# Attention scores from two float32r parts in the two halves of the PE rows, in place of three bf16 parts

## The chip, the cores and the metric

One Trainium2 chip, all 8 cores, each with its own share of the batch (2 of 16 sequences) and no exchange between them. The metric is the time of one execution on the device in microseconds (us), of the slowest core. Engines are called PE (matrix products; its weight loads are PEld), DVE (vector), ACT (scalar functions), POOL and SP (which issues the DMAs).

## The reference

A chain of blocks over `x` (16, 256, 128), with a context of 1601 rows per sequence: a mixture of experts, then self attention in windows, cross attention that keeps the top 16 scores, an MLP, self attention, cross attention, an MLP, and a last cross attention. Attention has 16 heads of 8 dimensions:

```python
# layer 1, cross attention (Lc = 1601, H = 16, D = 8, TOPK = 16)
q = (h @ w_q + b_q).reshape(B, L, H, D)
kv = (ctx @ w_kv + b_kv).reshape(B, Lc, 2, H, D)
k, v = (kv[:, :, 0], kv[:, :, 1])
scores = jnp.einsum('bqhd,bkhd->bhqk', q, k) / jnp.sqrt(jnp.float32(D))
top_s, top_i = jax.lax.top_k(scores, TOPK)
attn = jax.nn.softmax(top_s, axis=-1)
# layers 2 and 3: softmax over all scores
attn = jax.nn.softmax(jnp.einsum('bhnd,bhsd->bhns', q, k) * SCALE, axis=-1)
o = jnp.einsum('bhns,bhsd->bhnd', attn, v)
```

Everything is float32.

## The kernel before

The stages follow each other, each closed by a barrier of all engines: modulation, the context (ctx), evidence, experts, then self1, cross1 (the top 16), mlp1, self2, cross2, mlp2, cross3. Ahead of each attention, `prepare` normalises, projects and splits queries (and for self attention keys) and stores them in DRAM.

Queries and keys are split in three bf16 parts (`PARTS = 3`), and all nine products of a head are one matmul: a key holds its 3 parts of 8 dimensions three times, a query each part three times, 72 rows. Three more rows hold the shift of each query (its maximum, split in three again) against ones, four more the mask of the windows: 79 rows. `ks` and `qs` hold the four heads of a quad beside each other in all 128 rows; the rest of the rows is zero, set once by memsets (L118, L123).

An attention runs over 8 steps, a step being one quad of four heads of one sequence with all 256 queries. Per step:

- *fills* (`fill`, L831): scores with queries in the PSUM partitions, for the maximum. In cross2 and cross3 a fill is one bank of 512 keys (24 per step, and 2 fills with the four heads' last 65 keys), reduced by DVE (L1041). In cross1 it is all 1601 keys of one head and 128 queries (8 per step), in which DVE finds the 16th largest by MAX8, MATCH_REPLACE8, MAX8 (L1027, L1031, L1019). In self attention it is four heads by 256 keys (2 per step).
- *the shift*: POOL splits the maximum (`split_shift`, L771 to L774, four operations), PE transposes it (L838), ACT copies it (L944), SP sends it into the rows of `qs` (L675).
- *units* (`unit_scores`, L848): scores again with keys in the partitions, two heads by 256 queries in one bank, two units per chunk of 128 keys, 13 chunks; ACT takes the exponential (L962). In cross1 ACT first marks the scores below the threshold (L950) and PE adds that mask (`unit_mask`, L857).
- *weighing* (`weigh`, L868): the four heads of a chunk times the values, fp32, each head in its own 32 columns of PE.

`attention_order` writes one order of all these events that every engine follows: fills stand `lead` = 34 units ahead of their use (7 in self attention), the shift `lag` = 3 units after the last fill, the weighing of a chunk 3 units after it. Fills have three PSUM banks as slots in cross2 and cross3, one slot of four banks in cross1; units and the small events share the other banks in turn. In cross1 the order also holds 28 *side* items, which project the keys and values of cross2 and cross3 from the context, split the keys (ACT L980, L984, L992, POOL L782, L791) and store them.

## Time and profile before

| | |
|---|---|
| time, median of 3 runs | 1290.55 us (1273.69 to 1295.48) |
| profiled execution, slowest core (5): span | 1286.7 us |
| its own time beside the span | the profile gives the span alone; the median lies 3.85 us above it |
| spans of the 8 cores | 1264.7 to 1286.7 us |
| PE busy, share of the span | 956.1 us, 74% |
| DVE busy | 782.9 us, 61% |
| ACT busy | 686.6 us, 53% |
| POOL busy | 153.2 us, 12% |
| DMA | 76.05 MB, mean 59 GB/s |

The stages on core 5, by the first and last instructions of their tiles: context and evidence to 158 us, experts to 213, self1 to 294, cross1 from 294 (its first fill at 311, its last weighing at 745), mlp1 from 752, self2 from 776, cross2 from 853 (first fill 869, last weighing 1051), mlp2 from 1058, cross3 from 1078 (first fill 1094.5, last weighing 1277.7). Busy times of an engine are shares of stages with different limits, so the average of a column above says little about any one of them.

### The profile page before, as it was taken

What the parts mean: (1) busy time and instruction counts of PE and PEld (TensorE: products, weight loads), DVE (VectorE), ACT (ScalarE), POOL (GpSimd) and SP (SyncE); (2) the same over time, 40 slices, a digit from 0 to 9 for tenths busy, and PEclk for the clock granted to TensorE, in tenths of its full rate; (3) what the DMA queues carried; (4) which work ended last, traced back from release to release, by engine and by line L of the source; (5) the groups of instructions that cost most, each with busy time, mean ns of one, the idle gap of its engine ahead of it and who ended that gap; (6) DMA issues with size and microseconds to landing.
All of it is one profiled execution on the core that took longest, in us unless ns stands there. A gap on an engine that the chain in (4) does not pass through costs nothing. (4 is left out here: it accounts for less than half of the span.)

```text
span 1286.7 us, 17648 instructions; the slowest of 8 cores (1264.7 to 1286.7 us)
## 1 busy us (share of the span) xinstructions
PE 956.1 (74%) x6414; PEld 473.1 (37%) x6414; DVE 782.9 (61%) x1214; ACT 686.6 (53%) x1280; POOL 153.2 (12%) x380
## 2 busy tenths in 40 slices
PE   6546897583666776767667864849999975899997
PEld 5334775231443222223222242412444433244443
DVE  3444202432667999999999023529877712887770
ACT  0333122351545676666666942533887873387776
POOL 4010010111654000000000001101000000100000
PEclk9967865575667899898999975867999987799999
DMA  3797500303894012011101113111141221114100
GB/s 90 168 159 196 110 3 15 104 25 98 125 136 81 1 34 60 6 29 35 29 1 30 29 32 99 43 42 41 36 94 36 59 59 41 41 35 94 35 2 9
DMA packets 75211, 76.05 MB, mean 59 GB/s; under 512 B 10215, under 2 KB 66679, under 8 KB 72983
## 3 DMA queue, kind: packets, MB, share of 16 engines
q1 hardware_dynamic: 75126, 74.93, 26.9%
q8 instruction: 51, 0.84, 0.3%
q14 instruction: 34, 0.28, 0.1%
HBM read 51.62 MB, written 23.09 MB: 58 GB/s over the span
## 5 line engine op out<-in xcount | busy, mean ns | idle before, releaser
L962 ACT ACTIVATE cross_probs<-cross_st_ps,cross_exp_bias 128x512 f32<-128x512 f32 (+1 forms) x624 | 409.3, 695 | 62.4 <-PE cross_st_ps L848 60.9
L1041 DVE TENSOR_REDUCE cross_partial<-cross_s_ps 128x1 f32<-128x512 f32 (+1 forms) x416 | 259.1, 664 | 65.0 <-PE cross_s_ps L831 63.3
L831 PE MATMUL cross_s_ps<-ks_cross,qs_cross 128*128 128x512 bf16 (+1 forms) x768 | 232.5, 371 | 86.7 <-DVE cross_rest L1031 59.1
L848 PE MATMUL cross_st_ps<-qs_cross,ks_cross 128*128 128x256 bf16 (+1 forms) x1248 | 241.1, 281 | 12.7 <-ACT cross_probs L962 6.5
L868 PE MATMUL cross_pv_ps<-cross_probs,cross_v_pad 128*32 128x256 f32 (+1 forms) x2496 | 204.2, 400 | 14.4 <-issue 13.5
L950 ACT ACTIVATE cross_below<-cross_st_ps 128x512 bf16<-128x512 f32 (+1 forms) x208 | 127.4, 613 | 102.8 <-PE cross_st_ps L848 102.6
L848 PEld LDWEIGHTS cross_st_ps<-qs_cross,ks_cross 128*128 128x128 bf16 (+1 forms) x1248 | 108.8, 101 | 131.1 <-ACT cross_probs L962 52.8
L831 PEld LDWEIGHTS cross_s_ps<-ks_cross,qs_cross 128*128 128x128 bf16 x768 | 68.0, 102 | 228.9 <-DVE cross_partial L1041 81.8
L1027 DVE MAX8 cross_top_a<-cross_s_ps 128x8 f32<-128x1601 f32 x64 | 116.4, 1819 | 43.5 <-PE cross_s_ps L831 43.3
L1019 DVE MAX8 cross_top_b<-cross_rest 128x8 f32<-128x1601 f32 x64 | 116.3, 1819 | 0.0
L1031 DVE MATCH_REPLACE8 cross_rest<-cross_top_a,cross_s_ps 128x1601 f32<-128x1601 f32 x64 | 116.2, 1816 | 0.0
L857 PE MATMUL cross_st_ps<-cross_below,neg_ident_bf_sb 128*128 128x512 bf16 (+1 forms) x208 | 85.2, 410 | 13.0 <-ACT cross_below L950 10.2
L868 PEld LDWEIGHTS cross_pv_ps<-cross_probs,cross_v_pad 128*32 128x32 f32 (+1 forms) x2496 | 50.6, 109 | 84.5 <-issue 68.6
L1041 DVE TENSOR_REDUCE self_stat<-self_s_ps 128x4 f32<-128x1024 f32 x32 | 39.0, 1224 | 45.3 <-PE self_s_ps L831 45.3
L962 ACT ACTIVATE self_probs<-self_st_ps,self_exp_bias 128x512 f32<-128x512 f32 x64 | 43.3, 683 | 34.8 <-PE self_st_ps L848 34.2
L1070 DVE RECIPROCAL cross_inv<-cross_st_ps 128x8 f32<-128x8 f32 x24 | 4.7, 198 | 83.0 <-PE cross_st_ps L878 83.0
L771 POOL CAST cross_shift_parts<-cross_stat 128x8 bf16<-128x8 f32 x24 | 4.5, 190 | 412.6 <-DVE cross_stat L1058 215.1
L900 PE MATMUL cross_st_ps<-w_mod_sb,w_ctx_sb 128*128 128x256 f32 (+1 forms) x56 | 26.0, 559 | 34.2 <-DMA w_mod_sb<-ctx_turned 19.1
L980 ACT ACTIVATE w_first_sb<-cross_st_ps,cols_sb 128x256 bf16<-128x256 f32 (+1 forms) x28 | 12.7, 452 | 53.4 <-DMA k_cross<-w_first_sb 39.7
L831 PE MATMUL self_s_ps<-ks_self,qs_self 128*128 128x256 bf16 x128 | 25.5, 340 | 18.9 <-DMA ks_self<-k_self 18.9
L749 POOL COPY cross_v_pad<-cross_v_nat 128x384 f32<-128x384 f32 (+1 forms) x48 | 15.4, 354 | 181.5 <-PE cross_pv_ps L868 167.1
L857 PEld LDWEIGHTS cross_st_ps<-cross_below,neg_ident_bf_sb 128*128 128x128 bf16 (+1 forms) x208 | 21.3, 103 | 38.2 <-ACT cross_below L950 34.5
(264 smaller groups left out, 1052.5 us busy)
## 6 DMA issues: line engine op xcount, KB each, us to landing
ks_cross<-k_cross SPq DMA_DIRECT2D x72, 300.2 KB
cross_v_nat<-v_cross SPq DMA_DIRECT2D x6, 768.0 KB
k_cross<-w_first_sb SPq DMA_DIRECT2D x24, 192.0 KB
qs_cross<-q_parts SPq DMA_DIRECT2D x24, 150.0 KB, 6.9
q_parts<-cross_q_parts SPq DMA_DIRECT2D x18, 192.0 KB, 2.2
v_cross<-w_mod_sb SPq DMA_DIRECT2D x24, 128.0 KB
qs_self<-q_parts SPq DMA_DIRECT2D x16, 150.0 KB, 2.7
k_cross<-ctx_parts SPq DMA_DIRECT2D x6, 384.0 KB, 7.8
```

What stands on the lines that cost most here:

```text
L749: last = pool.tensor_copy(v_pad[g % 2][0:p, c0:c1, :, 0:D], v_heads[0:p, c0:c1, HQ * g:HQ * g + HQ, :])
L831: last = pe.matmul(s_ps[:, at:at + c1 - c0], qs[g][:, h, qt * 128:qt * 128 + 128], ks[g][:, h, c0:c1], start=True, stop=True)
L848: last = pe.matmul(bank("unit", s, u)[0:size[c], i * nq * 128:(i + 1) * nq * 128], ks[g][:, h, c * 128:c * 128 + size[c]], qs[g][:, h, q0 ...
L857: pe.matmul(bank("unit", s, u)[0:n, :], neg_ident[:, 0:n], below[:, at_unit % 3, :], start=False, stop=True, skip_group_check=True).then_i ...
L868: last = pe.matmul(pv_ps[32 * h:32 * h + 32, 0:nq * 128], v_pad[g % 2][0:size[c], c, h, :], probs[0:size[c], (s * NCH + c) % P_RING, h * n ...
L900: pe.matmul(bank("side", j)[:, 0:n], w_k, side_in[j % SIDE][:, 0:n], start=True, stop=True)
L950: act.activation(below[0:n, at_unit % 3, :], bank("unit", s, u)[0:n, :], ACT.Relu, scale=-1e20).then_inc(below_ready, 1)
L962: act.activation(probs[0:n, at_chunk % P_RING, p0:p0 + BANK], bank("unit", s, u)[0:n, :], ACT.Exp, bias=exp_bias[0:n, :]).then_inc(p_ready, 1)
L1019: dve.max(top_b[:, s % 2, i, :], rest[:, at_fill % 2, :]).then_inc(top_b_ready, 1)
L1027: dve.max(top_a[:, s % 2, i, :], s_ps[:, 0:nk]).then_inc(top_a_ready, 1)
L1031: dve.match_replace(rest[:, at_fill % 2, :], top_a[:, s % 2, i, :], s_ps[:, 0:nk], -3e38).then_inc(s_free, 1)
L1041: dve.tensor_reduce(out, s_ps[:, at:at + k * width].rearrange("p (k n) -> p k n", k=k), AX.X, ALU.max, negate=True).then_inc(s_free, 1)
```

## The change

Queries and keys are split in two parts of type float32r (4 bytes), and all four products are kept: 2 x 2 x 8 = 32 rows, 2 for the shift, 4 for the mask. A quad's heads 0 and 1 lie in rows 0 to 63 of `ks` and `qs`, heads 2 and 3 in rows 64 to 127, and a matmul names only the rows that it needs (34, or 38 with the mask). Rows that no matmul reads are not cleared any more; the rows of ones are set by memsets on POOL. ACT writes the first part, DVE the second; POOL's part of the split goes in `prepare`, and the side items lose one operation on ACT and one on POOL. Two units of a chunk, one in each half, are issued together, their matmuls in turn; fills alternate between the halves. In self attention a fill becomes two (two heads each), in three slots of one bank. A tail fill has 66 columns per head, not 65. Loads of a quad's keys are four DMAs instead of three, of its queries two instead of one, of its shift two instead of one. Stored queries, keys and their DRAM arrays are float32.

```diff
-PARTS = 3
+PARTS = 2
+HALVES = 2
+HALF = 64
+HH = HQ // HALVES
+LCP = LC + LC % 2
...
@@ modulation, gpsimd
-                for tile, cleared in clear:
-                    pool.memset(tile, 0.0).then_inc(cleared, 1)
+                for n, (tile, constant, ready) in enumerate(constants):
+                    if n > 0:
+                        pool.wait_ge(ready, n)
+                    pool.memset(tile, constant).then_inc(ready, 1)
...
@@ prepare, vector
-                            dve.tensor_tensor(remains[k][:, 0:n], value[k][u % 2][:, 0:n],
-                                              parts[k][u % 2][:, 0, 0:n], ALU.subtract).then_inc(remain_ready[k], 1)
-                            dve.wait_ge(remain_ready[k], count(it, u, 1, 1))
-                            dve.tensor_copy(parts[k][u % 2][:, 1, 0:n], remains[k][:, 0:n]).then_inc(middle_ready[k], 1)
+                            dve.tensor_tensor(parts[k][u % 2][:, 1, 0:n], value[k][u % 2][:, 0:n],
+                                              parts[k][u % 2][:, 0, 0:n].bitcast(F32), ALU.subtract).then_inc(split_ready[k], 1)
...
+def load_k(sp, store, k_parts, n, b, g):
+    for half in range(HALVES):
+        for j in range(PARTS):
+            row, head = half * HALF + j * PARTS * D, HQ * g + HH * half
+            sp.dma_start(store["ks"][g][row:row + PARTS * D, :, 0:n].bitcast(F32), k_parts[b, :, head:head + HH, :]
+                         ).then_inc(store["k_loaded"][g], 16)
...
@@ attention
-    SLOT, SLOTS = (4 * BANK, 1) if topk else (BANK, 3) if cross else (2 * BANK, 2)
+    SLOT, SLOTS = (4 * BANK, 1) if topk else (BANK, 3)
...
-            return ([[(n, c0, c0 + BANK, 0)] for n in range(n_tiles) for c0 in range(0, tail, BANK)]
...
-        return [[(h * nq + qt, 0, nk, h * nk) for h in range(HQ)] for qt in range(nq)]
+            pairs = [(h * nq + qt, (h + HH) * nq + qt) for h in range(HH) for qt in range(nq)]
+            return ([[(n, c0, c0 + BANK, 0)] for pair in pairs for c0 in range(0, tail, BANK) for n in pair]
...
+        return [[(h * nq + qt, 0, nk, (h - h0) * nk) for h in range(h0, h0 + HH)] for qt in range(nq) for h0 in range(0, HQ, HH)]
...
@@ fill
+                        half, i = divmod(h, HH)
+                        rows = slice(half * HALF, half * HALF + rows_qk)
+                        last = pe.matmul(s_ps[:, at:at + c1 - c0], qs[g][rows, i, qt * 128:qt * 128 + 128],
+                                         ks[g][rows, i, c0:c1], start=True, stop=True)
...
@@ unit_scores(s, u, pair)
+                    for i in range(HH):
+                        for v in range(u, u + pair):
+                            c, heads = units[s][v]
+                            half, at = divmod(heads[i], HH)
+                            rows = slice(half * HALF, half * HALF + rows_qk)
+                            last = pe.matmul(bank("unit", s, v)[0:size[c], i * nq * 128:(i + 1) * nq * 128],
+                                             ks[g][rows, at, c * 128:c * 128 + size[c]], qs[g][rows, at, q0 * 128:(q0 + nq) * 128],
+                                             start=(i == 0), stop=not topk, skip_group_check=True)
...
@@ the order on PE
                         if topk:
+                            unit_scores(*at, 1)
...
+                        elif at[1] % 2 == 0:
+                            unit_scores(*at, 2)
```

## Rows read from the trace of the kernel before

**Rows 1.** Windows, core 5: start and end, length, busy us, clock, DMA share

```profile
core 5: us, PE busy (x) PEld busy (x) DVE busy (x) ACT busy (x) POOL busy (x), PEclk, DMA share, GB/s
233.00:297.00 64.00, 47.00 (x300) 20.93 (x300) 26.50 (x46) 28.05 (x52) 8.35 (x44) 0.68 0.13 39
311.00:409.00 98.00, 58.49 (x217) 40.43 (x217) 59.99 (x48) 38.96 (x116) 54.73 (x93) 0.67 0.82 131
500.00:600.00 100.00, 71.54 (x486) 26.19 (x484) 97.79 (x85) 66.22 (x123) 3.50 (x14) 0.91 0.18 42
...
900.00:1050.00 150.00, 144.74 (x1398) 64.65 (x1394) 103.86 (x183) 123.67 (x208) 9.35 (x40) 1.00 0.25 54
1117.00:1258.00 141.00, 136.73 (x1288) 61.19 (x1287) 111.30 (x193) 113.48 (x188) 9.35 (x40) 1.00 0.18 38
1258.00:1278.00 20.00, 18.55 (x200) 7.70 (x200) 0.43 (x2) 18.70 (x34) 0.00 (x0) 1.00 0.00 1
```

**Rows 2.** Timeline, PE in cross3: start us, length us, engine, line, operation, shapes, count

```profile
1241.41 0.64 PE L868 MATMUL cross_pv_ps<-cross_probs,cross_v_pad 128*32 128x256 f32 x8
1241.98 0.39 PE L831 MATMUL cross_s_ps<-ks_cross,qs_cross 128*128 128x512 bf16 x1
1242.21 0.38 PE L848 MATMUL cross_st_ps<-qs_cross,ks_cross 128*128 128x256 bf16 x2
1242.43 0.38 PE L831 MATMUL cross_s_ps<-ks_cross,qs_cross 128*128 128x512 bf16 x1
1242.65 0.38 PE L848 MATMUL cross_st_ps<-qs_cross,ks_cross 128*128 128x256 bf16 x2
1242.96 0.42 PE L868 MATMUL cross_pv_ps<-cross_probs,cross_v_pad 65*32 65x256 f32 x4
```

**Rows 3.** Chain of work that ended last, cross3: start us, length us, what

```profile
1138.46 0.66 issue
...
1159.33 0.66 issue
...
1180.19 0.66 issue
```

**Rows 4.** Waits, 900 to 1050 us: us in total, times, longest

```profile
ACT cross_probs L962 <- PE cross_st_ps L848: 25.8, 76, 1.3
...
DVE cross_partial L1041 <- PE cross_s_ps L831: 24.0, 73, 1.0
```

**Rows 5.** The same chain, ahead of cross3's first unit

```profile
1095.13 15.12 DVE cross_partial L1041 x26
```

**Rows 6.** Timeline, PE in mlp2, fp32 products

```profile
1069.31 1.16 PE L1635 MATMUL mlp_out_ps<-w_rest_sb,mlp_hidden 128*128 128x128 f32 x8
...
1070.81 1.13 PE L1621 MATMUL mlp_a_ps<-mlp_x_t,w_rest_sb 128*128 128x256 f32 x4
```

**Rows 7.** Timeline, SP in cross3

```profile
1152.62 0.72 SPq L675 DMA_DIRECT2D qs_cross<-cross_shift_rows  x1
```

**Rows 8.** Timeline, DVE and PE in cross1

```profile
523.22 1.82 DVE L1019 MAX8 cross_top_b<-cross_rest 128x8 f32<-128x1601 f32 x1
...
523.44 0.84 PE L831 MATMUL cross_s_ps<-ks_cross,qs_cross 128*128 128x512 bf16 x4
...
524.95 1.81 DVE L1027 MAX8 cross_top_a<-cross_s_ps 128x8 f32<-128x1601 f32 x1
```

**Rows 9.** Waits, 311 to 409 us

```profile
DVE cross_top_a L1027 <- PE cross_s_ps L831: 43.3, 10, 8.2
```

**Rows 10.** Chain of work, the queries of cross3 being prepared

```profile
1085.98 0.30 DVE cross_q_parts L419
...
1086.43 0.67 POOL cross_q_parts L287
...
1090.59 0.54 SPq L232
...
1091.18 2.94 DMA qs_cross<-q_parts
```

**Rows 11.** Timeline, the start: memsets on POOL, ACT's last copies of the modulation

```profile
10.48 10.80 POOL L118 MEMSET ks_cross<- 128x6404 bf16 x2 [10.03 <-POOLq L1785]
...
35.71 0.38 ACT L94 ACTIVATE gates<-modulation_rows 128x256 f32<-128x256 f32 x1 [2.23 <-PE modulation_rows L110]
```

More of the change, by code:

```diff
@@ L12 @@
 BF16 = mybir.dt.bfloat16
+F32R = mybir.dt.float32r
 CORES = 8
@@ L278, in _ @@
                                        ).then_inc(bias_done, 1)
-                if NO:
-                    pool.wait_ge(bias_done, NO)
-                def split(it, b, u, first):
-                    n = items[u][2]
-                    for k, (_, kind, _, _) in enumerate(outs):
-                        if kind != "rows":
-                            pool.wait_ge(middle_ready[k], count(it, u, 1, 1))
-                            pool.tensor_tensor(parts[k][u % 2][:, 2, 0:n], remains[k][:, 0:n],
-                                               parts[k][u % 2][:, 1, 0:n], ALU.subtract).then_inc(split_ready[k], 1)
-                loop(pool, late=split)
             @block.tensor
@@ L526, in attention_order, with attention @@
     return order
-def attention(nc, tag, X, q_parts, k_parts, v_rows, nk, w_sb, bias_row, gate, shared, store, next_k=None, topk=False, side=()):
+def attention(nc, tag, X, q_parts, k_parts, v_rows, nk, w_sb, bias_row, gate, shared, store, next_k=None, topk=False, side=(), rows_qk=ROW_MASK):
     NCH = (nk + 127) // 128
@@ L656, in shift_bank @@
         def shift_bank(s):
-            return bank("shift", s)[0:PARTS * HQ * steps[s][3], 0:64].bitcast(BF16)
+            return bank("shift", s)[0:PARTS * HQ * steps[s][3], 0:128]
         def y_ps(b):
@@ L799, in _ @@
                         split_keys(*at)
-                    elif what == "keep":
-                        split_rest(*at)
                     elif what == "copy":
@@ L837, in shift, with unit_scores @@
                     take_bank("shift", s)
-                    pe.transpose(shift_bank(s), shift_parts[:, 0:PARTS * HQ * steps[s][3]], ident).then_inc(shift_t_ready, 1)
-                def unit_scores(s, u):
+                    pe.transpose(shift_bank(s), shift_parts[:, :, :, :].rearrange("p f i n -> p (f i n)").bitcast(F32), ident_f
+                                 ).then_inc(shift_t_ready, 1)
+                def unit_scores(s, u, pair):
                     b, g, q0, nq = steps[s]
-                    c, heads = units[s][u]
                     if u == 0:
-                        pe.wait_ge(shift_ready[s % 2], (s // 2 + 1) * 16)
-                    take_bank("unit", s, u)
-                    for i, h in enumerate(heads):
-                        last = pe.matmul(bank("unit", s, u)[0:size[c], i * nq * 128:(i + 1) * nq * 128],
-                                         ks[g][:, h, c * 128:c * 128 + size[c]], qs[g][:, h, q0 * 128:(q0 + nq) * 128],
-                                         start=(i == 0), stop=not topk, skip_group_check=True)
-                    last.then_inc(st_ready, 1)
+                        pe.wait_ge(shift_ready[s % 2], (s // 2 + 1) * 16 * HALVES)
+                    for v in range(u, u + pair):
+                        take_bank("unit", s, v)
+                    for i in range(HH):
+                        for v in range(u, u + pair):
+                            c, heads = units[s][v]
[4 more added lines that the diff above has]
+                                             start=(i == 0), stop=not topk, skip_group_check=True)
+                            if i == HH - 1:
+                                last.then_inc(st_ready, 1)
                 def unit_mask(s, u):
@@ L997, in _ @@
                         copy_side(*at)
-                    elif what == "keep":
-                        round_middle(*at)
                     elif what == "shift":
```

198 lines of the change are left out of this document (86 added, 112 removed).

## The prediction

> **What bounds the kernel now.** I read the windows first, then the instructions in order of time, then the waits. Three regimes show [rows 1]. In cross2 and cross3 (900 to 1050 us and 1117 to 1258 us, 291 us together) PE is busy 97% of the time at granted clock 1.00, while ACT and DVE are busy 69 to 82% of it. In cross1's steady part (500 to 600 us) it is DVE that is busy 98%, and PE 72%. In cross1's first 98 us nobody is full: the side items, which make the keys of the later layers, keep the DMA engines 82% busy.
>
> In cross3 one period of the PE stream is 1.55 us [rows 2]: a chunk's weighing (L868) from 1241.41 to 1241.98 (0.57), a fill (L831) of 512 columns 0.23, the chunk's first unit (L848, two matmuls of 256 columns) 0.22, a fill 0.22, the second unit 0.31 until the next weighing. Nothing is idle between. The 0.31 holds about 0.10 for going over to the 32-column tiles of L868. So scoring is 0.98 of 1.55 us. A step of 13 chunks takes 20.87 us by the chain, 1138.46 to 1159.33 to 1180.19 [rows 3]; 13 x 1.55 is 20.1, and the other 0.8 is the step's turns and the 0.66 us before its first weighing. The waits agree: DVE waits for L831 24 us and ACT for L848 26 us in 150 [rows 4]. PE is what ends last, so cheaper scoring counts there.
>
> **What the neighbours allow.** Ahead of cross3's first unit, with PE doing fills alone, DVE did 26 reductions (a step's own 26 fills) in 15.12 us, 0.58 each [rows 5]; with some 0.3 for finding the shift and normalising that is 15.4 us a step. ACT, after the last fill, is busy 18.70 of 20 us with 34 instructions, 0.55 each with the shorter copies among them [rows 1]; I take 0.58 for an exp, so 26 of them and 0.6 of copies are 15.7 us a step. Of these 15.7 no scoring can bring a step under.
>
> **The scoring matmuls.** Three bf16 parts in 72 rows become two 4-byte parts in 32 (34 and 38 with shift and mask), once for rows 0 to 63 and once for rows 64 to 127. Two numbers are not in this trace: what a column of float32r costs, and whether row halves overlap. For the column the ends are one bf16 column (256 in 0.11 us, half of a unit's 0.22 [rows 2]) and full fp32, where four instructions of 256 columns take 1.13 us, (1.13 - 0.38)/3 = 0.25 each (0.38 is how long the unit's two records of that width last [rows 2], about what the last one adds), and a product takes two of them: 0.50 us, over four times as much [rows 6]. I take the bf16 price, because the kernel itself splits off the low part, so the engine has nothing left to split, and I keep the other end as a rival. For the halves the nearest row is L868, four heads in four column tiles: four of its fp32 instructions of 256 columns last 0.42 us together [rows 2], where in a row they would start 0.25 us apart. Tiles do overlap there, and I take it for row halves too; the other end is no overlap at all.
>
> The engine sees weighing, then two fills side by side (the new order alternates the halves and an odd fill is followed at once by an even one), then the unit pair as two rounds of two matmuls: 0.57 + 0.23 + 0.21 + 0.10 = 1.11 us per chunk, 15.2 per step with the 0.8. The dear end is a weight load that isn't hidden: now both matmuls of a round need their 4-byte weights, and eight fp32 pairs of load and matmul of 128 columns last 1.16 us [rows 6], 0.13 each at most and 0.11 if the last one's latency is taken off. Six loads in a row would be 0.64 in place of 0.44: 1.31 per chunk, 17.8 per step. PE is then at 15.2 to 17.8 beside 15.4 and 15.7 for the others; three engines that close, coupled by three fill slots and four banks, don't all hide each other, so I take 16.9. The shift rows add a risk: now the issue from 1152.62, 0.72 us long [rows 7], and at most 2.9 us of landing (a q load's [rows 10]) end at 1156.2. The first weighing of the step, at 1160.0 [rows 3], comes four units of 0.77 after the first unit, so that starts at 1156.9: 0.7 us of slack. The rows leave six units ahead of it; with units of 0.65 us instead of 0.77 and a second issue of 0.72 the slack is gone: 0 to 0.5 us per step, inside the 16.9. PE-bound stretches hold 291/20.87 = 13.9 steps, so the gain is 13.9 x 4.0 = 55 us, from 43 (17.8) to 72 (15.7). The stretch without fills (1258 to 1278) is at ACT's pace already [rows 1]: nothing.
>
> On the price per column, the Trainium skill, FP8 and Floating Point Precision, TensorE Precision Notes, has both ends: full fp32 in four passes, and a reduced precision form that reads four bytes and drops the low bits. By that form the sum stands as made; no row of this trace shows it.
>
> **cross1.** A fill's four matmuls all lie in one half, and each unit is alone in its half, followed by a mask (L857) over all 128 rows. Nothing overlaps, and each of 208 units now has two changes of tiling. Between L848 and L868 a change costs about 0.10 us [rows 2]; 416 of them are 42 us of PE. The cover is PE's idle time: 28 us in each 100, some 80 over the 294 us [rows 1], so DVE keeps its pace. The tight place is the fill under the second MAX8: begun 0.22 us after it, done at 1.06, needed at 1.73 us [rows 8]. That is 0.67 us of slack against 0.1 to 0.3 lost. I take +2 us, from 0 to +10.
>
> The Trainium skill, TensorEngine Tiling (Array Packing), Key Properties, says that a change of tiling mode drains TensorE, which speaks against the change here; the 0.10 us above is what such a change costs in this trace, and at that price it is covered.
>
> The side items: DVE waits 43 us here for its fills, which stand in PE's order behind side items [rows 9]. A store of keys has a third more bytes in a third fewer, longer pieces; if it is some 25 of the 80 us in which the DMA engines are busy here [rows 1] (an estimate by its share of the bytes), that is from -8 to +8 us. The chain loses an ACT copy (L992) and a POOL subtraction (L791) per item. I take -3, from -8 to +8.
>
> **Preparing.** On the last item of a query the DVE copy (0.30 us), the POOL subtraction (0.67) and one of three DMA issues (0.54) go [rows 10]; a second issue for the q load comes back at about 0.4. -1.2 us each, with the hops, five times: -6 (-2 to -8).
>
> **Self attention.** Two fills per step become four, of half the size. PE is busy 47 of 64 us at clock 0.68 [rows 1], scoring gets cheaper, POOL's split is two operations, not four. Against that the last fill now stands four units ahead of its use, not five, and SP issues four k loads and two q loads ahead of the shift rows, which PE's next unit waits for. I take 0, from -8 to +8.
>
> **The start.** Twelve memsets on POOL replace six, and DVE's two go. POOL takes 10.8 us for two of 6404 elements [rows 11], 0.84 ns an element; eight of 3202 elements are 21.6, with the small ones and the waits about 23 us from 10.5 on, to 34. The phase's last work is ACT's copy ending at 36.1 [rows 11], so it costs nothing while that cover holds; memsets 20% slower would uncover 2 us, and without the cover all 23 would stand on the path.
>
> **Sum.** -55 + 2 - 3 - 6 = -62 us. The profiled execution spans 1286.7 us, 3.85 under the median of 1290.55, and I apply the difference to the median: 1229, ratio 0.952. This case's own range is 1203 (all at the cheap ends, not together) to 1265.
>
> **Rivals.** First, no net overlap: the halves run one after the other at bf16's column price, or overlap at two bf16 columns each. Then a chunk is 1.55 as now, and only -6 - 3 + 2 stays: 1284 us, in a range of 1270 to 1310. For it: no row shows row halves. This is also the case in which the change doesn't do what it says.
>
> Second, slower: float32r costs what fp32 costs. Then even with overlap the scoring part is 4 x 0.43 + 0.10 = 1.8 and a chunk 2.4 us, +0.83 x 13 x 13.9 = +150; cross1's fill of 1601 columns takes 2.7 us against 1.73 under the second MAX8, about +1.1 x 64 = +70. Together 1500 us. It turns slower from the point where two side-by-side columns cost more than two bf16 columns. For it: the bytes are fp32's. Against it: there are four products in 32 rows, one instruction each. A milder form, two columns' price without overlap, gives a chunk of 2.4 too.
>
> Third, the clock: with less to do, PE's clock may fall from 2.4 to 1.2 GHz. At 1.2 the chunk is about 2.0 us, +0.45 x 13 x 13.9 = +81: 1310 with the rest of the gains. Against it: cross1 grants 0.91 with PE 72% busy [rows 1], and PE would be at 90% here. At 0.93 the chunk is 1.19, within the main range.
>
> **Chances.** Forecast 0.66, no net overlap 0.18, fp32's price 0.11, clock 0.05. Under 1265 (2%, about what a measurement of this kernel tells from no change) lies nearly all of the first: faster 0.65, same 0.20, slower 0.15. The range leaves out the slow cases, the upper part of the second and little below: 1203 to 1296.
>
> **What would show it.** L831 in single halves starting together in pairs, one record of 512 columns some 0.38 us long as now; the L848 pairs likewise; a cross2 step of 16 to 17.8 us, with waits now shared by DVE, ACT and PE; cross1's 500 to 600 still 98% DVE; no change at 36 us. A record of L831 twice as long, or starts one after the other, is the first rival; four times, the second. A sum of PE starts that is right while the clock row reads under 0.9 is the third.

## The result, and the profile after

The changed kernel takes 1576.47 us (median of 4 runs, 1574.41 to 1578.40) beside 1282.12 us for the kernel before on the same chip: ratio 1.238, 95% interval 1.2357 to 1.2405. The forecast was 1229, its range ended at 1296. The profiled execution spans 1574.0 us on the slowest core, 7.

The page of the changed kernel: busy time, then the clock granted to TensorE in 40 slices, in tenths of 2.4 GHz.

```profile
span 1574.0 us, 17764 instructions; the slowest of 8 cores (1565.7 to 1574.0 us)
PE 1334.9 (85%) x6414; PEld 703.0 (45%) x6414; DVE 773.3 (49%) x1222; ACT 701.8 (45%) x1252; POOL 110.8 (7%) x256
PE   5558856558899999999997567699999958999998
...
PEclk9878855555555555555555655555555565555555
```

PE is at nine tenths and more in 21 of the 40 slices, and its clock reads 5 from the sixth slice to the end, but for two slices of 6. The windows that answer to [rows 1] (self1, cross1's steady part, cross2, cross3, and cross3's stretch without fills):

```profile
core 7: us, PE busy (x) PEld busy (x) DVE busy (x) ACT busy (x) POOL busy (x), PEclk, DMA share, GB/s
220.00:290.00 70.00, 47.46 (x254) 24.23 (x254) 21.76 (x44) 21.96 (x43) 4.16 (x20) 0.50 0.09 24
...
500.00:600.00 100.00, 100.00 (x387) 46.22 (x387) 80.33 (x70) 57.00 (x97) 2.08 (x8) 0.50 0.15 28
...
1060.00:1200.00 140.00, 140.00 (x857) 69.30 (x857) 75.05 (x130) 74.03 (x123) 4.55 (x18) 0.50 0.20 34
1350.00:1500.00 150.00, 150.00 (x919) 73.17 (x915) 81.61 (x140) 80.00 (x133) 4.81 (x18) 0.50 0.19 32
1545.00:1563.00 18.00, 18.00 (x136) 7.02 (x132) 0.07 (x1) 12.65 (x20) 0.00 (x0) 0.50 0.00 1
```

Read clock and PE column together: 100 of 100, 140 of 140 and 150 of 150 us busy, and 0.50 in each; before it was 0.91 and 1.00. In cross1 DVE falls from 98 to 80% busy: the bound has gone over to PE. One chunk of cross3 on PE, to be laid beside [rows 2] (start, length, count):

```profile
1408.42 0.79 PE L812 MATMUL cross_s_ps<-ks_cross,qs_cross 34*128 34x512 f32 x2
1409.02 0.63 PE L834 MATMUL cross_st_ps<-qs_cross,ks_cross 34*128 34x256 f32 x4
1409.57 1.08 PE L855 MATMUL cross_pv_ps<-cross_probs,cross_v_pad 128*32 128x256 f32 x8
1410.58 0.79 PE L812 MATMUL cross_s_ps<-ks_cross,qs_cross 34*128 34x512 f32 x2
```

The two fills share one row: they lie in the two halves and run side by side, as the change says. The period is 2.16 us (1408.42 to 1410.58): fills 0.60, units 0.55, weighing 1.01. The weighing (L855), whose shape the change leaves alone, took 0.57 [rows 2]; at half the clock it takes nearly twice that. The chain that ended last repeats every 30.6 us, a step of 20.87 before [rows 3]:

```profile
1400.85 0.78 PE cross_s_ps L812 x3
...
1431.43 0.78 PE cross_s_ps L812 x3
```

The waits of 1350 to 1500 us answer to [rows 4]. Both neighbours now wait for PE nearly half of the time (of 150 us, after 26 and 24 before):

```profile
ACT cross_probs L950 <- PE cross_st_ps L834: 70.2, 62, 4.5
DVE cross_partial L1023 <- PE cross_s_ps L812: 65.9, 69, 1.8
```

Where the time went, by stage, for every kernel of this study: us from the first fill or weighing of the stage to its last weighing in the profiled execution, median of the eight cores. "c1 start" is cross1 from its first fill to its first weighing, the other cross columns run from first to last weighing. The medians in the last column come from more than one chip: the kernel before took 1282.1 us beside the changed kernel, 1272 to 1274 beside the kernels from b79 to b74, 1288.7 beside w6, w7, b6 and a8, and 1277.1 beside w8 and w9. Totals are therefore compared by the ratio to the kernel before on the same chip.

```
         self1  c1 start  cross1  self2  cross2  cross3   median us
before    50      103      331     49     159     159
after     77       94      428     76     235     235     1576.5
b79       63      104      334     63     228     211     1494.6
b64       64      106      400     64     283     283     1632.4
b34       64      101      400     63     283     283     1629.8
a64       75       92      428     76     144     144     1399.4
w1        75       93      332     76     144     145     1294.3
w2        77       92      333     74     145     145     1299.1
w3        76       89      333     77     174     174     1352.7
w4        73       89      333     72     144     145     1278.8
w5        73       86      332     72     144     144     1274.2
a32       74       91      428     73     235     235     1557.2
b74       66      102      331     64     159     159     1317.5
w6        66       88      332     66     145     144     1265.7
w7        69       94      332     68     144     145     1273.5
b6        53      107      331     52     159     159     1297.4
a8        73       98      428     72     235     235     1573.2
w9        66       87      331     65     144     145     1257.3
w8        59       86      332     58     144     144     1240.9
```

In b79 the medians of cross2 and cross3 hide a spread over the cores, 200 to 282 and 170 to 238 us; in the other kernels the cores agree within 4 us in these two stages.

After against before: cross1 +97, cross2 and cross3 +76 each, the two self attentions +27 each, cross1's start -8: 295 us, where the medians differ by 294. (The stretches that the table leaves out cancel in part: self1's first fill comes 11 us earlier, at 215.2 for 226.3, medians of the cores, and the gaps between the attentions are 6 us longer in all.) So there are two things to explain, 249 us in the cross attentions and 54 in self attention.

### The profile page after: what moved, and what is told of

Same layout as the page of the kernel before. It is cut to its first block and busy times, and to the rows that moved or that the text cites. A ratio compares the mean times of both kernels' runs of the same rounds, so it can differ in the third digit from the quotient of the medians.

```text
span 1574.0 us, 17764 instructions; the slowest of 8 cores (1565.7 to 1574.0 us)
## 1 busy us (share of the span) xinstructions
PE 1334.9 (85%) x6414; PEld 703.0 (45%) x6414; DVE 773.3 (49%) x1222; ACT 701.8 (45%) x1252; POOL 110.8 (7%) x256
## 5 line engine op out<-in xcount | busy, mean ns | idle before, releaser
L855 PE MATMUL cross_pv_ps<-cross_probs,cross_v_pad 128*32 128x256 f32 (+1 forms) x2496 | 335.6, 633 | 0.0
L812 PE MATMUL cross_s_ps<-ks_cross,qs_cross 34*128 34x512 f32 (+1 forms) x768 | 305.9, 649 | 26.2 <-DMA qs_cross<-q_parts 23.9
L834 PE MATMUL cross_st_ps<-qs_cross,ks_cross 34*128 34x256 f32 (+1 forms) x1248 | 323.1, 453 | 5.4 <-DMA qs_cross<-cross_shift_rows 3.5
L834 PEld LDWEIGHTS cross_st_ps<-qs_cross,ks_cross 34*128 34x128 f32 (+1 forms) x1248 | 245.6, 312 | 144.1 <-ACT cross_probs L950 81.0
L812 PEld LDWEIGHTS cross_s_ps<-ks_cross,qs_cross 34*128 34x128 f32 x768 | 165.8, 299 | 235.1 <-DVE cross_partial L1023 157.4
L844 PE MATMUL cross_st_ps<-cross_below,neg_ident_bf_sb 128*128 128x512 bf16 (+1 forms) x208 | 126.9, 610 | 0.1
L855 PEld LDWEIGHTS cross_pv_ps<-cross_probs,cross_v_pad 128*32 128x32 f32 (+1 forms) x2496 | 63.5, 140 | 94.8 <-issue 67.7
L1023 DVE TENSOR_REDUCE self_stat<-self_s_ps 128x2 f32<-128x512 f32 x64 | 42.2, 688 | 87.7 <-PE self_s_ps L812 87.7
L834 PE MATMUL self_st_ps<-qs_self,ks_self 38*128 38x256 f32 (+1 forms) x128 | 29.6, 482 | 41.4 <-DMA qs_self<-self_shift_rows 40.7
L812 PE MATMUL self_s_ps<-ks_self,qs_self 38*128 38x256 f32 (+1 forms) x128 | 35.7, 488 | 21.2 <-DMA ks_self<-k_self 20.5
L812 PEld LDWEIGHTS self_s_ps<-ks_self,qs_self 38*128 38x128 f32 (+1 forms) x128 | 23.2, 311 | 44.9 <-issue 40.2
```

The source lines that it names most:

```text
L812: last = pe.matmul(s_ps[:, at:at + c1 - c0], qs[g][rows, i, qt * 128:qt * 128 + 128], ks[g][rows, i, c0:c1], start=True, stop=True)
L834: last = pe.matmul(bank("unit", s, v)[0:size[c], i * nq * 128:(i + 1) * nq * 128], ks[g][rows, at, c * 128:c * 128 + size[c]], qs[g][rows, ...
L844: pe.matmul(bank("unit", s, u)[0:n, :], neg_ident[:, 0:n], below[:, at_unit % 3, :], start=False, stop=True, skip_group_check=True).then_i ...
L855: last = pe.matmul(pv_ps[32 * h:32 * h + 32, 0:nq * 128], v_pad[g % 2][0:size[c], c, h, :], probs[0:size[c], (s * NCH + c) % P_RING, h * n ...
L1023: dve.tensor_reduce(out, s_ps[:, at:at + k * width].rearrange("p (k n) -> p k n", k=k)[:, :, 0:min(c1, nk) - c0], AX.X, ALU.max, negate=Tr ...
```

## Experiments: the clock

Theory A, in the expectations below, is that the granted clock follows how many rows the matmuls name, zero rows included; its rivals stand beside it. D and E, F and G are about self attention and are stated in the expectations of w4 and w6.

**The kernel before, with fewer rows named.** The bf16 kernel's fills and units name 128 rows, of which 79 carry anything; the others are zeros. One edit each: 79 rows, 64 rows, 34 rows. b79 computes the same result; b64 and b34 leave out 64 of the 72 product rows, so their results are not the reference's and only their times are of use.

```
-  qs[g][:, h, ...], ks[g][:, h, c0:c1]
+  qs[g][0:ROW_END, h, ...], ks[g][0:ROW_END, h, c0:c1]     # b79
+  qs[g][64:128, h, ...], ks[g][64:128, h, c0:c1]           # b64
+  qs[g][64:98, h, ...], ks[g][64:98, h, c0:c1]             # b34
```

> The kernel before, whose fills and units (L831, L848) name rows 0 to 78 instead of all 128; the 49 rows left off hold only zeros, so the result and the count of columns are the same. Theory A (the clock is granted by how much of the array a matmul uses, and rows that are not named don't count): the mean clock falls under 0.80 from 0.84 and the time rises by 2 to 8%. Theory B (the clock falls because float32r or the two-halves tiling is counted low, rows don't matter): clock 0.84 and time as before, within 0.5%.

> The kernel before with fills and units over rows 64 to 127 alone (leaves out 64 of the 72 product rows; the last part's products, the shift and the mask stay). Same instructions and columns, bf16, no overlap. Theory A: clock between that of 79 rows and that of 34, time 1350 to 1600 us. Theory B: as before, within 1%.

> The kernel before with fills and units over rows 64 to 97 alone (34 rows, as many as the changed kernel names; leaves out the same 64 product rows). Theory A: granted clock near 0.5 through cross2 and cross3, whose period goes from 1.55 to over 2.5 us per chunk, 1600 us or more. Theory B: as before, within 1%.

b79 takes 1494.62 us (two runs, 1494.35 and 1494.89) against 1273.81: 17% slower for leaving off 49 rows of zeros, with the same instructions, columns, order and data. b64 stands at 1.282 (1.277 to 1.288), b34 at 1.280 (1.275 to 1.286). Rows matter, then, as theory A has it, but its sizes missed twice: b79 was expected 2 to 8% slower, and b64 between b79 and b34, where it took as long as b34. Windows of b79, cross1 and cross2, on its slowest core:

```profile
core 6: us, PE busy (x) PEld busy (x) DVE busy (x) ACT busy (x) POOL busy (x), PEclk, DMA share, GB/s
...
500.00:600.00 100.00, 78.21 (x482) 28.80 (x489) 97.31 (x88) 66.58 (x122) 2.86 (x12) 0.83 0.10 23
930.00:1050.00 120.00, 119.02 (x616) 41.71 (x615) 57.84 (x95) 58.11 (x91) 4.93 (x20) 0.50 0.19 43
```

And of b34:

```profile
500.00:600.00 100.00, 96.65 (x409) 25.09 (x414) 84.53 (x71) 59.23 (x104) 2.09 (x8) 0.50 0.13 31
1100.00:1250.00 150.00, 148.59 (x781) 49.95 (x773) 61.30 (x101) 73.50 (x116) 5.10 (x22) 0.50 0.12 27
```

A PE that is busy 119 of 120 us is granted 0.50. Neither the 4-byte format nor the halves are needed for that: bf16 with fewer rows does it alone.

In b64 and b34 the clock of cross2 is 0.50 on every core (960 to 1100 us). With 79 rows it is not settled by the rows. On seven of b79's eight cores it rises to 1.00 in the middle of cross2 with the same instructions going on; on core 1 this comes between 1005 and 1010 us, and PE is busy 95 to 100% on both sides:

```profile
950.00:1000.00 50.00, 49.76 (x262) 17.21 (x260) 24.42 (x39) 24.85 (x38) 1.43 (x6) 0.50 0.17 39
...
1050.00:1100.00 50.00, 47.39 (x464) 20.96 (x463) 31.83 (x57) 41.90 (x71) 2.86 (x12) 1.00 0.23 51
```

So the 17% is the time of the slowest core, 1493 us, on which cross2 stayed at 0.50 to its end and the rise came late in cross3; the fastest took 1356. What sets the moment of the rise is not shown.

**The changed kernel, with 64 rows of each half named in the cross attentions**, the 30 rows in between set to zero at the start; self attention stays at 38 and 34.

```
-  [(tile[:, :, LC:LCP].bitcast(F32), 0.0, rows_set) for tile in ks_cross]
+  [(tile[:, :, :].bitcast(F32), 0.0, rows_set) for tile in ks_cross + qs_cross]
   ...
-  topk, side)
+  topk, side, rows_qk=HALF)
```

> The changed kernel with all 64 rows of a half named in the cross attentions' fills and units, rows 34 to 63 and 98 to 127 holding zeros from memsets at the start (about 13 us more on POOL there). Theory A: two halves fill all 128 rows, the clock of cross2 and cross3 comes back to 0.9 or more and their chunk to 1.1 to 1.3 us; 1230 to 1330 us. If zeros or the type are what counts (theory B), clock 0.56 and 1576 us plus some 10.

1399.35 us, ratio 1.099 (1.0945 to 1.104), 177 us under the changed kernel for nothing but zeros. Windows (cross1, cross3), and PE in cross3:

```profile
500.00:600.00 100.00, 100.00 (x391) 46.01 (x393) 79.03 (x70) 57.61 (x98) 2.10 (x8) 0.50 0.15 28
...
1270.00:1360.00 90.00, 87.78 (x925) 47.89 (x922) 79.70 (x142) 79.73 (x135) 5.24 (x20) 1.00 0.24 44
```

```profile
1300.21 0.64 PE L855 MATMUL cross_pv_ps<-cross_probs,cross_v_pad 128*32 128x256 f32 x8
1300.78 0.50 PE L812 MATMUL cross_s_ps<-ks_cross,qs_cross 64*128 64x512 f32 x2
1301.11 0.40 PE L834 MATMUL cross_st_ps<-qs_cross,ks_cross 64*128 64x256 f32 x4
1301.44 0.64 PE L855 MATMUL cross_pv_ps<-cross_probs,cross_v_pad 128*32 128x256 f32 x8
```

In cross2 and cross3, where two halves of 64 rows run side by side, the clock is 1.00, the chunk 1.23 us (0.57 + 0.33 + 0.33) and the step 18.2. In cross1, where each matmul has 64 rows and no partner in the other half, it stays at 0.50 and 428 us.

**Queries widened, so that cross1 can name 128 rows.** The query tile holds all four heads of a quad, each in its own half, with zeros in the other; a matmul over all 128 rows of two heads' keys then scores one head. w1 names 128 rows in cross1 and 64 in cross2 and cross3; w2 names 128 in self attention too; w3 names 128 everywhere, so that nothing overlaps. All three clear the query tiles after self1 (5 us).

```
-  qs_cross = [sb(f"qs_cross{g}", [128, HH, T], F32R) ...]
+  qs_cross = [sb(f"qs_cross{g}", [128, HQ, T], F32R) ...]
-  rows = slice(half * HALF, half * HALF + rows_qk)
+  rows = slice(0, 128) if rows_qk == 128 else slice(half * HALF, half * HALF + rows_qk)
```

> The changed kernel with query tiles that hold all eight heads of a quad again, each head's query rows in its own half and zeros in the other (the key tiles stay as changed, two heads side by side). In cross1 a matmul names all 128 rows, so no two overlap (the other half's products are zero and the result is the reference's); in cross2 and cross3 it names the 64 rows of its own half and two halves may overlap; self attention stays at 38 and 34 rows. It adds a clearing of the query tiles between self1 and cross1. Theory A (the granted clock follows how many rows are named, zero rows included): cross1 comes back to a clock of about 0.9 and about 44.8 us from quad step to quad step (56.1 in the changed kernel), cross2 and cross3 keep the 18.2 us step of the run with 64 rows at clock 1.00, and only self attention stays at 0.50: 1250 to 1290 us. Theory B (it is the pairing, two heads side by side in one tile, that costs the clock, or something of cross1 alone such as its dense stream of fills): cross1 stays at 0.50 and 56 us a step, and the time stays within 1% of 1399 us.

> As the kernel with widened queries, and self attention names all 128 rows too (its tiles zeroed at the start, so that the other rows multiply zeros). Theory A: the clock of both self attentions leaves 0.50, and about 15 to 25 us go of each beside the kernel with 38 and 34 rows there; the total is 1225 to 1260 us, faster than the kernel before by 1 to 4%, with the granted clock of the run at or above the 0.87 of before. Theory B: self attention was at the low clock for another reason (the evictions' gaps), it gives nothing, and the time is that of the kernel with 38 and 34 rows within 0.5%.

> As the kernel with widened queries and 128 rows in self attention, and cross2 and cross3 name all 128 rows as well, so that nothing overlaps anywhere and every matmul streams the same columns as before. It isolates the overlap of the two halves. If the overlap is what makes the step 18.2 us, this kernel's step is back at 20.9 us or a little over, and the kernel is slower than the one with 64-row halves by about 2.7 us on 14 steps of each of two stages, some 35 to 75 us less the cover of other work: 1265 to 1295 us, near the kernel before. If the gain of the 64-row halves came from the clock alone (0.88 to 0.95 before, 1.00 there) it stays at about 18 us a step and within 0.5% of the kernel with 64-row halves.

w1: 1294.32 us, ratio 1.018 (1.014 to 1.022). Its windows in cross1 and cross2:

```profile
500.00:600.00 100.00, 77.99 (x491) 43.26 (x494) 97.77 (x85) 66.61 (x123) 2.75 (x10) 0.93 0.21 37
1000.00:1040.00 40.00, 39.07 (x401) 21.37 (x401) 34.60 (x62) 34.20 (x58) 2.10 (x8) 1.00 0.33 52
```

cross1 is back at 332 us and DVE at 98%. Since half of a query column is zeros here, the granted clock again went with the rows that are named, not with what they hold. The total is a little over the 1250 to 1290 expected, and w2 missed clearly: 1299.12 (1.025, 1.018 to 1.033) where 1225 to 1260 was expected. Naming 128 rows raises self1's clock (235 to 275 us: 0.66 to 0.81 on w2's cores) and its time stays at 77 us: something else ends last there. That was the second thing, below.

w3: 1352.72 (1.064, 1.061 to 1.068), 54 us over w2, for the overlap alone: steps of 22.9 us against 18.2. That is more than the 1265 to 1295 expected, which took the step of bf16, 20.9. One chunk:

```profile
1207.09 0.73 PE L815 MATMUL cross_s_ps<-ks_cross,qs_cross 128*128 128x512 f32 x2
1207.66 0.63 PE L837 MATMUL cross_st_ps<-qs_cross,ks_cross 128*128 128x256 f32 x4
1208.22 0.64 PE L858 MATMUL cross_pv_ps<-cross_probs,cross_v_pad 128*32 128x256 f32 x8
1208.79 0.73 PE L815 MATMUL cross_s_ps<-ks_cross,qs_cross 128*128 128x512 f32 x2
```

Without overlap a chunk takes 1.70 us where bf16 took 1.55: two fills 0.57 for 0.45, and four unit matmuls 0.56 for 0.53. So float32r is nowhere near fp32's price per column: the units cost nearly what bf16's did, and each fill 0.06 us more. This fits the weight loads, two of float32r in 0.30 us here and one of bf16 in 0.10, but the loads weren't tried by themselves.

```profile
1208.79 0.30 PEld L815 LDWEIGHTS cross_s_ps<-ks_cross,qs_cross 128*128 128x128 f32 x2 [0.41 <-DVE cross_partial L1026]
```

## Experiments: self attention

What PE waits for, in self1 of the kernel before (core 0) and of the changed one (core 7): us, times, longest.

```profile
PE self_st_ps L848 <- DMA qs_self<-self_shift_rows: 3.3, 4, 1.4
```

```profile
PE self_st_ps L834 <- DMA qs_self<-self_shift_rows: 21.7, 8, 4.6
```

Every step waits for the shift rows. In w2 they are issued at 249.42 us and land at 254.85, and meanwhile the DMA engines are 0.12 busy, which is 2 of 16. They move the query load ahead of the shift rows, 68 packets of 2 KB of 0.084 us each, in some 3.2 us:

```profile
250.80:254.00 3.20, 0.00 (x0) 0.00 (x0) 0.73 (x2) 0.00 (x0) 0.39 (x2) 0.89 0.12 45
```

The load has 34 rows per half; before it had 75. The Trainium skill, DMA: Bandwidth & Descriptors, section "Why a DMA increments its semaphore by 16 and not by 1", says that a transfer runs on the largest number of engines, up to 16, that divides the size of its outermost dimension on both sides. By that 75 rows go on 15 engines, 34 on 2 and 32 on 16. The trace agrees for 34 with its 0.12.

**The load in 32 and 2 rows** (w4 is w2 with it, w5 also leaves out the clearing, a32 is the changed kernel with it), **and in the kernel before 74 and 1 rows for 75** (b74).

```
+  for r0, r1 in ((0, ROW_SHIFT), (ROW_SHIFT, ROW_MASK)):
-      sp.dma_start(qs[g][row:row + ROW_MASK, ...], q_parts[b, :, ...])
+      sp.dma_start(qs[g][row + r0:row + r1, ...], q_parts[b, r0:r1, ...])
```

> The kernel with widened queries and 128 rows in self attention and cross1, with one edit: the load of a quad's queries (34 rows of 2 KB per half) is issued as 32 rows and 2 rows. Theory D (in that kernel a self attention takes 73 to 79 us from first fill to last weighing against 48 to 52 before, because its 34-row load moves on 2 of the 16 DMA engines, 68 packets of 84 ns from 250.75 to 254.0 us in the trace, and the shift rows that PE waits for queue behind it): the 32 rows spread over the engines, the shift rows land under 2.5 us after their issue instead of 5.2, both self attentions come back to 48 to 56 us, and the total is 1235 to 1262 us, 1 to 3% under the kernel before. Theory E (self attention is slow for the fills being four instead of two and standing four units ahead, or for SP's longer chain of issues): the extra two issues per load make it no better, self attention stays at 73 us or more, and the total is 1299 us or above.

> As the kernel with the load in 32 and 2 rows, without the clearing of the query tiles between self1 and cross1 (5 us there, from 8 to 13 us between the last weighing and the next matmul); the mask rows are zeroed instead by eight small loads at the start of self2's preparation. In cross1 the key rows opposite the mask rows are zero already. Theory D and E alike: 3 to 6 us under the kernel with the load in 32 and 2 rows, unless the eight issues at self2's start stand ahead of its first loads and give 3 us back. With theory D 1230 to 1258 us.

> The changed kernel (38 and 34 rows named everywhere, clock 0.5) with the load of a quad's queries issued as 32 rows and 2 rows, and nothing else. Theory D: its self attentions, 75 to 78 us each, lose the wait for the shift rows but stay at the low clock, so 52 to 65 us each; the total falls by 25 to 50 us from 1576 to 1525 to 1552, and cross1, cross2 and cross3 keep their 428 and 235 us. Theory E: within 0.5% of 1576.

> The kernel before with the load of a quad's queries (75 rows of 2 KB) issued as 74 rows and 1 row, and nothing else. Theory D (how a load's rows divide decides how many DMA engines move it: 34 rows went on 2, and 74 is 2 times 37): 74 packets on 2 engines take 84 x 37 = 3.1 us, the shift rows queue behind them, and each self attention takes 65 to 80 us against 48 to 52: 1290 to 1325 us in all, 2 to 4% slower. Against it (the engines are not tied to the division of the rows): within 0.5% of the kernel before, or up to 5 us for the second issue.

b74: 1317.54 us, ratio 1.035 (1.033 to 1.038), each self attention 15 us longer, for 75 rows as 74 and 1. While its 74 rows move, the DMA share is 0.17, two engines and little beside them:

```profile
246.00:247.80 1.80, 0.00 (x0) 0.00 (x0) 0.53 (x1) 0.21 (x1) 0.78 (x4) 1.00 0.17 60
```

In the other direction it gave less than theory D expected, and all three runs missed their ranges: w4 1278.77 (1.002, 0.997 to 1.006), w5 1274.15 (1.001, 0.999 to 1.003), a32 1557.24 (1.223). That is 20 us in either kernel, but only 2 to 4 of the 27 in each self attention; most of the rest came between the stages, where the load lies on the chain. SP's queue and the wait in w4 show what is late next:

```profile
246.97 1.83 SPq L424 DMA_DIRECT2D ks_self<-k_self  x4
...
248.84 1.65 SPq L432 DMA_DIRECT2D qs_cross<-q_parts  x4
...
250.53 1.29 SPq L675 DMA_DIRECT2D qs_cross<-self_shift_rows  x2
...
252.96 0.74 PE L838 MATMUL self_st_ps<-qs_cross,ks_self 128*128 128x256 f32 x4 [2.15 <-DMA qs_cross<-self_shift_rows]
```

The copy that makes the shift rows ended at 249.31; their issue starts at 250.53, behind eight others. Much of this delay is the price of the divided load, which has four issues for two. In the changed kernel, where it has two, the issue follows the copy by 0.3 us, and in the steps on either side by 0.02 and 0.03:

```profile
246.90 0.25 ACT L932 ACTIVATE self_shift_rows<-self_st_ps 16x128 f32<-16x128 f32 x1
...
247.46 1.28 SPq L671 DMA_DIRECT2D qs_self<-self_shift_rows  x2
```

So dividing the load took 3 us from the time between issue and use (5.4 in w2, 2.4 in w4) and gave 1 us of it back in the queue.

**Place and queue.** Four fills a step where there were two put the shift one unit nearer to its use: written out, the order had two units between them before and has one after. A lead of 8 units instead of 7 restores it (w6 is w5 with 8, w7 with 9, a8 the changed kernel with 8, b6 the kernel before with 6, which gives it the changed kernel's place). w8 and w9 issue the shift rows of self attention on ScalarE's queue, behind the copy, with 8 and 7.

```
-  "self": (7, 2, 1, 1, 2, 3, 4)
+  "self": (8, 2, 1, 1, 2, 3, 4)
-  elif what == "shift": send_shift(*at)                   # in SP's loop
+  elif what == "shift" and cross: send_shift(*at, sp)
+  if not cross: send_shift(*at, act)                      # in ScalarE's, after copy_shift
```

> The widened kernel without the clearing and with the load in 32 and 2 rows, with one number changed: the fills of self attention are issued eight units ahead instead of seven. Theory F (dividing a step's two fills into four put the step's last fill, and with it the turning of the shift rows for the next step, one unit nearer to their use: one unit and its weighing stand between the turned shift and the unit that needs it, two before; with 8 it is two again): the waits for the shift rows, 22 us in a self attention, fall to under 8, both self attentions go from 72 to 54 to 62 us, and the total from 1274 to 1242 to 1256 us, 1.3 to 2.5% under the kernel before. Theory G (it is SP's queue: eight issues for keys and queries, 3.5 us, stand ahead of the shift rows' two wherever the turn stands): self attention stays within 3 us of 72, and the total within 0.5% of 1274.

> As the kernel with eight units, with nine: three units between the turned shift and its use, and with F a further 0 to 8 us of the two self attentions, 1236 to 1256 us, unless the earlier fills now wait for slots or for keys that are still on their way; with G within 0.5% of 1274 again.

> The kernel before with the fills of self attention issued six units ahead instead of seven, and nothing else: its shift then stands one unit ahead of its use, as in the changed kernel. Theory F: each self attention takes 56 to 68 us instead of 50, 1285 to 1310 us in all, 1 to 3% slower. Theory G: under 3 us each, within 0.5% of the kernel before.

> The changed kernel as it is (34-row load, 38 and 34 rows named) with the fills of self attention eight units ahead, and nothing else. Theory F with the load's 2 engines as a second cause of its own: the load still delays the shift rows by 3 us, but one more unit covers them, each self attention goes from 77 to 60 to 70 us, and the total from 1576 to 1545 to 1565 us. Theory G: within 0.5% of 1576.

> The kernel with the fills of self attention eight units ahead, in which in self attention the shift rows are issued on ScalarE's queue, right behind the copy that makes them, and no longer on SP's behind eight loads of keys and queries (three and a half us of issues a step, 248.11 to 251.63 in that kernel's trace, with the shift issue from 251.67). Theory G (SP's queue is the rest): the 15 to 17 us by which its self attention (66 us) is still over the kernel before (49 to 50) go by more than half, to 50 to 58 us each, and the total from 1266 to 1240 to 1256 us. Rival (what is left is the clock or the four smaller fills with their own reductions and weight loads): within 3 us of 66 each, and within 0.5% in all.

> The same issue on ScalarE's queue, with the fills seven units ahead as in the changed kernel. It tells the place from the queue: if the queue alone was it, both self attentions are as with eight (50 to 58 us each); if the place is a cause of its own, they stay some 7 us longer each, 57 to 65 us, as 72.5 and 66 us stood with SP's queue.

The place alone does little: b6 1297.42 us, ratio 1.007 (1.003 to 1.011), 3 to 4 us a stage, and a8 1573.16, 4 us a stage; both were expected to do more, 6 us and up in b6 and 7 in a8. So were w6 and w7, at 54 to 62 us a stage and 1236 to 1256 in all. Once the load is spread, place and queue make a table of two by two for a self attention: 72.5 us (7, SP), 66 (8, SP), 65.5 (7, ScalarE), 58.5 (8, ScalarE). They add, at some 7 us each (6.5 to 7.5). A lead of 9 gives 3 back (w7 1273.48, ratio 0.987). PE's wait for the shift rows in self1, in w5, w6, w9 and w8:

```profile
PE self_st_ps L838 <- DMA qs_cross<-self_shift_rows: 19.8, 8, 5.1
```

```profile
PE self_st_ps L838 <- DMA qs_cross<-self_shift_rows: 8.2, 7, 3.8
```

```profile
PE self_st_ps L838 <- DMA qs_cross<-self_shift_rows: 13.8, 8, 2.5
```

```profile
PE self_st_ps L838 <- DMA qs_cross<-self_shift_rows: 2.7, 3, 1.3
```

w6 takes 1265.71 us, ratio 0.983 (0.976 to 0.990), w9 1257.30, 0.985 (0.979 to 0.991), and **w8 1240.88, ratio 0.972 (0.964 to 0.981)**: the change with full rows named, the load divided and the shift rows moved is faster than both kernels, though the near end of the interval, 0.981, leaves open whether by 2%. In w8 the issue follows the copy at once:

```profile
246.66 0.27 ACT L936 ACTIVATE self_shift_rows<-self_st_ps 16x128 f32<-16x128 f32 x1
...
246.96 1.28 ACTq L665 DMA_DIRECT2D qs_cross<-self_shift_rows  x2
```

Some 9 us of each self attention are still over the kernel before. What holds them was not tried.

**The clock counts here too.** b34 has the loads, fills and order of the kernel before and names 34 rows. From 235 to 275 us its clock is 0.50 on all cores, before it is 0.69 to 1.00, and each self attention takes 64 us for 49 to 50. In the changed kernel, at 0.50 too, this cost lies under the late shift rows: w2 raised the clock and gained nothing. The 18 us of w8 over the changed kernel are therefore load, place, queue and clock together; no run has the first three at a clock of 0.50, so the clock's share in them is open.

## Why the prediction was wrong

**The step that failed is the third rival's: that the clock would stay up because PE stays busy.** "Against it: cross1 grants 0.91 with PE 72% busy, and PE would be at 90% here" took busy time as what keeps the clock. PE was 100% busy and the clock 0.50 in the windows of all three cross attentions. What the runs showed in its place is that the clock goes with the number of rows that the matmuls name, zero rows included: b79, b64 and b34 lost it by naming fewer, and a64 and w1 won it back with zeros. The rival itself gave another reason, "with less to do", and that was not it either: b79 has as much to do as the kernel before. The Trainium skill, TensorE: Matmul & The Clock Gate, section "What's actually happening", lets the clock follow how busy PE has been. This case's rows differ: 0.50 with PE busy 119.02 of 120 us in b79, and the measurement decides.

The trace of the kernel before already had a row against the argument. In the experts, on core 5, PE is busy 90% of 21 us at a clock of 0.52:

```profile
192.00:213.00 21.00, 18.98 (x60) 13.57 (x59) 3.80 (x10) 0.77 (x2) 0.00 (x0) 0.52 0.00 1
```

Of these 60 matmuls 24 name a single row (L1477, L1484 and L1500, biases times a row of ones). That doesn't prove the rule, since they also have shapes of their own, but it shows that a busy PE doesn't always have the full clock, and 5% was too little for the rival.

Its price was wrong as well. A chunk of 2.0 us for 1.55 is +81 us and already has the cheaper scoring in it; taking the gain of 55 off again gave 1310, where the other terms alone (-7) give 1365. The two stages cost 152 (steps of 30.6 us, chunks of 2.16), and cross1's 97 were left out: there PE's spare 28 us in 100 are gone at half the clock.

**The scoring matmuls.** The mechanism held. float32r costs nearly bf16's price, the halves overlap (w3 against w2), and at clock 1.00 the chunk is 1.23 us, between the 1.11 taken and the dear end 1.31. The fill pair takes 0.33 and not 0.23, the unit pair 0.33 and not 0.31. The step is 18.2, over the dear end of 17.8, although the chunk is not: 13 chunks of 1.23 are 16.0, and the rest of a step is 2.2 us where 0.8 was taken. In a64's step from 1289.94 us on, the weighings that follow a chunk with tail fills come 1.45 us after the one before, and the two at the turn of the step 1.75 and 2.02, 0.44 of it a wait for POOL's padding of the values (L745). So the term -55 is -30 even with the clock (159 to 144 us twice): the chunk was taken too small by 0.12 us and the rest of the step by 1.4. The first two rivals, no net overlap and fp32's price, are out.

**cross1.** It was +97 by the clock (and is 332 us for 331 in w1). Whether the changes of tiling with single halves cost the 2 us forecast stays open: no run has them in cross1 at full clock.

**The side items** gave 8 us, not 3, the end of their range; the preparation in front of each attention gave nothing where 1.2 was expected (11.1 us from cross3's first projection matmul to its first fill, 11.7 after). The chain of the changed kernel, beside [rows 10]:

```profile
1298.63 0.44 SPq L428
...
1299.12 4.85 DMA qs_cross<-q_parts
```

The landing took 4.85 us for 2.94: the 34 rows on two engines. With the load divided, the time from projection to first fill fell from 11.9 us in w2 to 9.6 in w4, 1.5 us under the kernel before: the saving was there, under the slower load.

**Self attention** was put at 0 (-8 to +8) and cost 54 us. Both reasons for a loss stood in the text, the last fill four units ahead instead of five and the six issues ahead of the shift rows, and were set against gains of engines that end nothing there. They weren't costed as a chain: copy, issues, landing, first unit. Measured, the place costs 3 to 4 us a stage by itself (b6, a8), and the six issues next to nothing: the shift rows' own issue follows the copy by 0.02 to 0.3 us. Two reasons were overlooked, the 34-row load and the low clock. In the changed kernel they cover one another: undone alone, place or load gives 2 to 5 us a stage and the clock none (w1 to w2), all together (w8) 18.

**The start** went as forecast: twelve memsets, 23.11 us in all, ending at 35.2 us under ACT's copies (37.7), and self1's first fill came no later.

```profile
12.05 23.11 POOL L124 MEMSET ks_cross<- 128x2 f32 x12 [11.61 <-POOLq L1768]
```

## What to carry to other kernels

Fewer rows in a matmul were not free here: where they save no columns, try naming all rows and filling them with zeros, and look at the granted clock of each stage before believing any sum of durations. Look also for a window of the trace before in which the argument would fail; one was there. Where the size of a load's outer dimension changes, count the engines it will run on. Where a transfer stands between two steps of one engine, cost its whole chain (place in the order, queue ahead of it, landing), since undoing one of several delays may show nothing, and a remedy may lengthen another link, as the divided load did to the queue.

## What the hardware showed that was not expected

- Granted clock by the rows that fills and units name, PE busy 95 to 100% unless said: in cross2 or cross3, 128 rows 1.00, 79 rows 0.50 and later in the same stage 1.00, 64 and 34 rows 0.50, two halves of 34 at once 0.50, two halves of 64 at once 1.00. In cross1, on the slowest core: 128 rows 0.91 to 0.95 (PE 72 to 78% busy), 79 rows 0.83 (PE 78%; 0.76 to 0.85 over the cores), 64 rows in one half 0.50 (PE 100%).
- 49 rows of zeros left off: 1273.81 to 1494.62 us, and cores that end 137 us apart.
- A load of 75 rows divided as 74 and 1: 3.5% of the whole kernel.
